# A recommendation tower on one core: layer 2 with swapped operands, layer 3 on VectorE, and a new order of the second stage

## The diff under test

- Layer 2 takes the outputs of layer 1 as weights and W_top2 as the moving operand: four matmuls of 256 columns for each tile instead of eight of 128; the samples lie on the partitions, the 256 outputs on the columns.
- VectorE then adds the bias (broadcast over the partitions by the load) and, in a second operation, takes the maximum, multiplies by W_top3 and sums the row into one column of y. The third layer's matmuls, ScalarE's part in layers 2 and 3 and the copy of y are gone.
- y is stored in four stores, one for each tile, each of 128 partitions by one element, in place of three stores from one partition.
- The second stage of the list stands in a new order.

```diff
     order.append(("compare", NL - 1, 0))
     order += [
-              ("part", NL - 2, 0), ("part", NL - 2, 1), ("part", NL - 1, 0), ("part", NL - 1, 1), ("part", NL - 2, 2),
-              ("gram", 0, (0, 4)), ("turn", 1, 2), ("bottom", 0, 0), ("part", NL - 2, 3), ("gram", 0, (4, 16)),
-              ("part", NL - 1, 2), ("part", NL - 1, 3), ("turn", 1, 3), ("gram", 0, (16, 32)), ("turn", 2, 0),
-              ("bottom", 0, 1), ("turn", 2, 1), ("turn", 2, 2), ("gram", 1, (0, 12)), ("bottom", 1, 0),
-              ("pairs", 0, 0), ("gram", 1, (12, 16)), ("turn", 2, 3), ("l1", 0, 0), ("gram", 1, (16, 32)),
-              ("l1", 0, 1), ("l1", 0, 2), ("l1", 0, 3), ("turn", 3, 0), ("gram", 2, (0, 12)), ("bottom", 1, 1),
-              ("l2", 0, 0), ("l2", 0, 1), ("pairs", 1, 0), ("gram", 2, (12, 24)), ("l1", 1, 0), ("l1", 1, 1),
-              ("turn", 3, 1), ("l1", 1, 2), ("gram", 2, (24, 32)), ("l1", 1, 3), ("l3", 0, 0), ("bottom", 2, 0),
-              ("turn", 3, 2), ("l2", 1, 0), ("bottom", 2, 1), ("turn", 3, 3), ("pairs", 2, 0), ("bottom", 3, 0),
-              ("gram", 3, (0, 16)), ("l1", 2, 0), ("l2", 1, 1), ("l1", 2, 1), ("gram", 3, (16, 32)), ("l1", 2, 2),
-              ("l1", 2, 3), ("l2", 2, 0), ("l3", 1, 0), ("bottom", 3, 1), ("pairs", 3, 0), ("l2", 2, 1), ("l1", 3, 0),
-              ("l1", 3, 1), ("l1", 3, 2), ("l1", 3, 3), ("l2", 3, 0), ("l2", 3, 1), ("l3", 2, 0), ("l3", 3, 0)]
+              ("part", NL - 2, 0), ("part", NL - 2, 1), ("part", NL - 1, 0), ("part", NL - 1, 1), ("gram", 0, (0, 8)),
+              ("turn", 1, 2), ("part", NL - 2, 2), ("turn", 1, 3), ("gram", 0, (8, 20)), ("part", NL - 2, 3),
+              ("part", NL - 1, 2), ("gram", 0, (20, 32)), ("turn", 2, 0), ("part", NL - 1, 3), ("turn", 2, 1),
+              ("bottom", 0, 0), ("gram", 1, (0, 12)), ("bottom", 0, 1), ("pairs", 0, 0), ("turn", 2, 2),
+              ("bottom", 1, 0), ("turn", 2, 3), ("gram", 1, (12, 28)), ("l1", 0, 0), ("l1", 0, 1),
+              ("gram", 1, (28, 32)), ("l1", 0, 2), ("gram", 2, (0, 8)), ("l1", 0, 3), ("gram", 2, (8, 12)),
+              ("bottom", 1, 1), ("turn", 3, 0), ("pairs", 1, 0), ("gram", 2, (12, 28)), ("l2", 0, 0), ("l1", 1, 0),
+              ("gram", 2, (28, 32)), ("turn", 3, 1), ("l1", 1, 1), ("l1", 1, 2), ("bottom", 2, 0), ("turn", 3, 2),
+              ("bottom", 2, 1), ("turn", 3, 3), ("pairs", 2, 0), ("l1", 1, 3), ("gram", 3, (0, 20)), ("l2", 1, 0),
+              ("l1", 2, 0), ("gram", 3, (20, 32)), ("l1", 2, 1), ("l1", 2, 2), ("l1", 2, 3), ("l2", 2, 0),
+              ("pairs", 3, 0), ("bottom", 3, 0), ("bottom", 3, 1), ("l1", 3, 0), ("l1", 3, 1), ("l1", 3, 2),
+              ("l1", 3, 3), ("l2", 3, 0)]
...
-        h2 = sb("h2", [128, 2, M2, LANES])
+        h2 = sb("h2", [128, H2])
+        weighted = sb("weighted", [128, H2])
         z = sb("z", [128, NF * DELTAS])
-        y = sb("y", [1, B])
+        y = sb("y", [128, TILES])
...
-            sp.dma_start(b2_sb[:], b2).then_inc(w2_in, 16)
-            sp.dma_start(w3_sb[:], w3).then_inc(w2_in, 16)
+            sp.dma_start(b2_sb[:], b2.broadcast_to([128, H2])).then_inc(w2_in, 16)
+            sp.dma_start(w3_sb[:], w3.broadcast_to([128, H2])).then_inc(w2_in, 16)
...
-            for a, b in STORES:
-                sp.wait_ge(y_ready, b)
-                sp.dma_start(out[a * LANES:b * LANES, :].rearrange("b o -> o b"),
-                             y[:, a * LANES:b * LANES]).then_inc(out_done, 16)
-            sp.wait_ge(out_done, 16 * len(STORES))
+            for t in range(TILES):
+                sp.wait_ge(y_ready, t + 1)
+                sp.dma_start(out[t * LANES:(t + 1) * LANES, :], y[:, t:t + 1]).then_inc(out_done, 16)
+            sp.wait_ge(out_done, 16 * TILES)
...
-                elif step == "l2":
-                    if t >= 2:
-                        act.wait_ge(l3_done, t - 1)
-                    if t == TILES - 1 and part == 1:
-                        continue
-                    b = bank(step, t, part)
-                    if t == 0:
-                        act.wait_ge(w2_in, 16 * 3)
-                    act.wait_ge(l2_done, M2 * t + part + 1)
-                    nc.scalar.activation(h2[:, t % 2, part, :], ring[:, b, 0:LANES], ACT.Relu,
-                                         bias=b2_sb[:, part:part + 1]).then_inc(h2_act, 1)
-                elif step == "l3":
-                    b = bank(step, t)
-                    act.wait_ge(l3_done, t + 1)
-                    nc.scalar.copy(y[0:1, t * LANES:(t + 1) * LANES], ring[0:1, b, 0:LANES]).then_inc(y_ready, 1)
...
-                elif step == "l2" and (t, part) == (TILES - 1, 1):
-                    dve.wait_ge(w2_in, 16 * 3)
-                    dve.wait_ge(l3_done, t - 1)
-                    b = bank(step, t, 1)
-                    dve.wait_ge(l2_done, M2 * t + 2)
-                    nc.vector.tensor_scalar(h2[:, t % 2, 1, :], ring[:, b, 0:LANES],
-                                            b2_sb[:, 1:2], 0.0, ALU.add, ALU.max).then_inc(h2_dve, 1)
+                elif step == "l2":
+                    if t == 0:
+                        dve.wait_ge(w2_in, 16 * 3)
+                    if t:
+                        dve.wait_ge(y_ready, t)
+                    dve.wait_ge(l2_done, t + 1)
+                    nc.vector.tensor_tensor(h2[:], ring[:, bank(step, t), 0:H2], b2_sb[:], ALU.add).then_inc(h2_biased, 1)
+                    dve.wait_ge(h2_biased, t + 1)
+                    nc.vector.scalar_tensor_tensor(weighted[:], h2[:], 0.0, w3_sb[:], ALU.max, ALU.mult,
+                                                   accum_out=y[:, t:t + 1]).then_inc(y_ready, 1)
...
                 elif step == "l2":
-                    if (t, part) != (TILES - 1, 1):
-                        wait_emptied(step, t, part)
-                    if t == 0 and part == 0:
+                    wait_emptied(step, t)
+                    if t == 0:
                         pe.wait_ge(w2_in, 16 * 3)
-                    if t < TILES - 1:
-                        turns = [(k, part) for k in range(M1)]
-                    elif part == 0:
-
-                        wait_emptied(step, t, 1)
-                        turns = [(0, 0), (1, 0), (0, 1), (1, 1), (2, 0), (3, 0)]
-                    else:
-                        turns = [(2, 1), (3, 1)]
-                    for k, m in turns:
-                        if m == 0:
-                            pe.wait_ge(h1_ready, M1 * t + k + 1)
-                        mm = nc.tensor.matmul(ring[:, bank(step, t, m), 0:LANES], w2_sb[:, k, m * 128:(m + 1) * 128],
-                                              h1[:, t % 2, k, :], start=(k == 0), stop=(k == M1 - 1))
+                    for k in range(M1):
+                        pe.wait_ge(h1_ready, M1 * t + k + 1)
+                        mm = nc.tensor.matmul(ring[:, b, 0:H2], h1[:, t % 2, k, :], w2_sb[:, k, :], start=(k == 0),
+                                              stop=(k == M1 - 1))
                     mm.then_inc(l2_done, 1)
-                elif step == "l3":
-                    wait_emptied(step, t)
-                    for k in range(M2):
-                        if t == TILES - 1 and k == 1:
-                            pe.wait_ge(h2_dve, 1)
-                        else:
-                            pe.wait_ge(h2_act, M2 * t + k + 1)
-                        mm = nc.tensor.matmul(ring[0:1, b, 0:LANES], w3_sb[:, k:k + 1], h2[:, t % 2, k, :],
-                                              start=(k == 0), stop=(k == M2 - 1))
-                    mm.then_inc(l3_done, 1)
```

More of the change, by code:

```diff
@@ L69 @@
 HL_RING = 2
-STORES = ((0, 1), (1, 2), (2, TILES))
 RAW_RING = 4
@@ L105, in work_order @@
     order += [
-              ("part", NL - 2, 0), ("part", NL - 2, 1), ("part", NL - 1, 0), ("part", NL - 1, 1), ("part", NL - 2, 2),
-              ("gram", 0, (0, 4)), ("turn", 1, 2), ("bottom", 0, 0), ("part", NL - 2, 3), ("gram", 0, (4, 16)),
-              ("part", NL - 1, 2), ("part", NL - 1, 3), ("turn", 1, 3), ("gram", 0, (16, 32)), ("turn", 2, 0),
-              ("bottom", 0, 1), ("turn", 2, 1), ("turn", 2, 2), ("gram", 1, (0, 12)), ("bottom", 1, 0),
-              ("pairs", 0, 0), ("gram", 1, (12, 16)), ("turn", 2, 3), ("l1", 0, 0), ("gram", 1, (16, 32)),
[3 rows of a table removed]
-              ("turn", 3, 2), ("l2", 1, 0), ("bottom", 2, 1), ("turn", 3, 3), ("pairs", 2, 0), ("bottom", 3, 0),
[3 rows of a table removed]
+              ("part", NL - 2, 0), ("part", NL - 2, 1), ("part", NL - 1, 0), ("part", NL - 1, 1), ("gram", 0, (0, 8)),
[10 more added lines that the diff above has]
+              ("l1", 3, 3), ("l2", 3, 0)]
     return order
 ORDER = work_order()
-USES = [s for s in ORDER if s[0] in ("turn", "pairs", "l2", "l3")]
+USES = [s for s in ORDER if s[0] in ("turn", "pairs", "l2")]
 def bank(step, i, part=0):
@@ L209, in tower @@
         w2_sb = sb("w2_sb", [128, M1, H2])
-        w3_sb = sb("w3_sb", [128, M2])
+        w3_sb = sb("w3_sb", [128, H2])
         b1_sb = sb("b1_sb", [128, M1])
```

(53 more changed lines are left out.)

## The computation

```python
# 512 samples; 26 tables of 128 columns; z: the 351 products of pairs of 27 vectors
e = jnp.stack([tbl_f[ids[:, f]] for f in range(26)], axis=1)
all_emb = jnp.concatenate([bottom[:, None, :], e], axis=1)
z = jnp.einsum('bfd,bgd->bfg', all_emb, all_emb)[:, TRIU_I, TRIU_J]
h = jnp.concatenate([z, bottom], axis=1)             # 512 x 479
h = jnp.maximum(h @ W_top1 + b_top1, 0.0)            # 512 x 512
h = jnp.maximum(h @ W_top2 + b_top2, 0.0)            # 512 x 256
y = h @ W_top3                                       # 512 x 1
```

## Where the time went without the edit

| what | before |
|---|---|
| median of the timed runs | 105.02 us |
| the profiled execution's own time | 104.85 us |
| its span | 103.1 us |
| TensorE busy (PE), matmul records | 98.4 us (95%), 1546 |
| VectorE busy (DVE) | 65.1 us (63%) |
| ScalarE busy (ACT) | 56.5 us (55%) |
| GpSimd busy (POOL) | 59.5 us (58%) |
| granted TensorE clock | full in all slices |

### One profiled run, no edit

How to read it: one execution, slowest core, us unless ns; L and a number is a source line. 1 busy time by engine, 2 the same in 40 slices (tenths; PEclk the granted TensorE clock), 3 DMA queues, 4 the chain that set the end, 5 groups by cost and what they waited for, 6 DMA issues and landing times.

```text
span 103.1 us, 3630 instructions
## 1 busy us (share of the span) xinstructions
PE 98.4 (95%) x1546; PEld 83.7 (81%) x1546; DVE 65.1 (63%) x158; ACT 56.5 (55%) x96; POOL 59.5 (58%) x63
## 2 busy tenths in 40 slices
PE   4998999999999999999989999999999999999993
PEld 4766777888888888888978978789889799988981
DVE  2499999999999999999993008309300560084000
ACT  5548859909939995993422336334264445424331
POOL 2777877777787778777777777777773000000000
PEclk9999999999999999999999999999999999999999
DMA  1989999999999989868511222221211000000000
GB/s 61 249 261 248 207 269 257 244 260 255 238 230 230 223 191 254 213 164 235 199 38 51 57 65 59 59 64 53 57 56 52 6 3 6 6 0 7 0 0 0
DMA packets 6223, 13.22 MB, mean 128 GB/s; under 512 B 2028, under 2 KB 2555, under 8 KB 6207
## 3 DMA queue, kind: packets, MB, share of 16 engines
q1 hardware_dynamic: 4246, 9.25, 35.8%
q0 software_dynamic: 1792, 3.67, 14.3%
q10 hardware_dynamic: 168, 0.07, 0.3%
HBM read 12.97 MB, written 0.01 MB: 126 GB/s over the span
## 4 chain that ended last, share of the span: by engine, by line
PE 52%; DVE 36%; issue 7%; ACT 2%; POOL 1%; ACTq 0%; POOLq 0%; DVEq 0%
DVE onehot L505 26%; PE acc L676 12%; PE acc L710 11%; DVE lo L491 9%; PE ring L731 6%; PE acc L701 4%; PE acc L641 4%; PE ring L653 4%; PE acc L613 4%; PE ring L741 2%; PE acc L571 2%; PE ring L684 2%; DVE onehot L517 1%; PE acc L585 1%; ACT far L364 1%
## 5 line engine op out<-in xcount | busy, mean ns | idle before, releaser
L333 POOL DMA_INDIRECT rows<-tbl,ids_sb x56 | 58.8, 1050 | 18.3 <-issue 16.8
L505 DVE TENSOR_SCALAR onehot<-far 125x512 fp32r<-125x512 f32 (+1 forms) x95 | 33.5, 411 | 1.3 <-ACT far L364 1.3
L613 PE MATMUL acc<-onehot,hi 125*128 125x512 f32 x84 | 23.7, 405 | 0.3 <-DVE onehot L505 0.3
L613 PE MATMUL acc<-onehot,lo 125*128 125x512 f32 x84 | 22.5, 392 | 0.1
L526 DVE COPY gram<-acc 128x432 f32<-128x432 f32 x4 | 3.7, 913 | 25.7 <-PE acc L676 25.7
L613 PEld LDWEIGHTS acc<-onehot,lo 125*128 125x128 f32 x84 | 15.7, 188 | 3.8 <-DVE lo L491 0.4
L613 PEld LDWEIGHTS acc<-onehot,hi 125*128 125x128 f32 x84 | 15.0, 188 | 4.4 <-DVE onehot L505 1.8
L350 ACT CAST hi<-raw 125x1024 fp32r<-125x1024 f32 (+1 forms) x11 | 12.0, 1087 | 11.1 <-PE acc L613 6.2
L491 DVE TENSOR_TENSOR lo<-raw,hi 125x512 fp32r<-125x512 f32 (+1 forms) x24 | 16.8, 700 | 0.0
L676 PE MATMUL acc<-emb 128*27 128x27 f32 x1024 | 13.1, 193 | 0.5
L676 PEld LDWEIGHTS acc<-emb 128*27 128x27 f32 x1024 | 10.9, 104 | 3.0 <-issue 1.4
(11 more groups left out here) (42 smaller groups left out, 80.9 us busy)
## 6 DMA issues: line engine op xcount, KB each, us to landing
raw<-tbl SPq DMA_DIRECT2D x9, 448.0 KB
raw<-tbl SPq DMA_DIRECT2D x2, 560.0 KB
ids_b<-ids SPq DMA_DIRECT2D x4, 256.0 KB, 9.2
rows<-tbl,ids_sb POOLq DMA_INDIRECT x56, 6.5
w1z<-w SPq DMA_DIRECT2D x3, 234.0 KB
w_sb<-w SPq DMA_DIRECT2D x1, 512.0 KB, 4.9
raw<-tbl SPq DMA_DIRECT2D x9, 52.0 KB
raw<-tbl SPq DMA_DIRECT2D x2, 224.0 KB
```

The lines of the kernel that those rows point to most:

```text
L333: nc.gpsimd.indirect_dma_start(out=rows[:, t, slot, :], out_offset=None, in_=tables[table], in_offset=bass.IndirectOffsetOnAxis(ap=ids_sb[ ...
L505: ins = nc.vector.tensor_scalar(onehot[:, n % OH_RING, k, of], far[:, t % FAR_RING, of], float(c), None, ALU.is_equal)
L613: mm = nc.tensor.matmul(acc[:, look_bank(t), :], part_of[:, t % HL_RING, c * D:(c + 1) * D], onehot[:, n % OH_RING, k, :], start=(half == ...
```

## On the chip

The edit cost 10.7% of the run time.

The changed kernel takes 116.71 us (median of 10 runs, 115.55 to 117.85), the kernel before 105.04 us beside it: a ratio of 1.1068, with a 95% interval of 1.1023 to 1.1112. It is slower by over 10%, where 103.7 us was forecast. The profiled execution took 114.69 us, a little less than the timed ones, and its span is 112.7 us against 103.1.

The account below looks back on a forecast made before the run. From about 52 us the kernel was taken as a single stream of TensorE work plus the tail. Gains of 2.05 us less 0.75 us lost made 1.3 us gained, to 103.7 us, range 102.9 to 104.7.

Parts of the forecast that it names:

- the last store, 128 pieces of 4 bytes, may cost 0.1 us more: At the kernel's end, storing the last column of y as 128 pieces of 4 bytes was to add perhaps 0.1 us.
- 0.45 us at the first gram: Gram of tile 0, now right behind the first halves, was to wait for ScalarE's copy (52.22 to 52.89): 0.45 us lost.
- 0.2 us at VectorE's work on the pairs of tiles 1 and 2: VectorE's pair chain, about 3.5 us, covered by only 3.3 to 3.6 us of other TensorE work: 0.2 us lost.
- The way to slower that the forecast named: Tile 3's earlier turns meet unlanded gathers and pair transposes starve TensorE: together 2 us, for 105.7 us; slower given 0.05.
- layer 3 off TensorE: Layer 3's four products, all on TensorE's stream, were to go: 2.16 us, 1.08 us of it at the end.
- the two VectorE operations: New tail after the last layer 2: 0.5 and 0.4 us for 256 columns, hand-overs 1.1 us.
- 0.2 us off layer 2: Layer 2 as 32 records of 256 columns, not 64 of 128, at 7.2 us: 0.2 us saved for fewer starts.

## Afterwards

### Why the prediction was wrong

The forecast was 103.7 us; measured were 116.71. Two of its steps failed, and together with what hangs on each they are the whole miss: with both taken out the rest of the change takes 104.05 us, 1.0 us less than the kernel before (ratio 0.9879, 0.9809 to 0.9949), and inside the range that was forecast. The main cause of the slower time is the last store, which takes 7.65 us to the end of the span in place of 1.47.

**Failed: "the last store, 128 pieces of 4 bytes, may cost 0.1 us more".** This is the main cause. From its issue to the end of the span the store took 7.65 us where the old row took 1.47, so 6.2 us more. With y turned on TensorE and stored as four rows, and nothing else changed, the kernel fell from 116.71 to 109.35 us. Measured alone, 128 pieces of 4 bytes side by side took 7.4 to 8.7 us, the same pieces 512 bytes apart 1.45 us and 128 rows of 512 bytes 1.93 to 2.69 us; the pieces side by side were carried as quickly as those apart, and only the signal of completion came late. So the cost sits in small pieces that lie next to each other in memory, which is just what a column of partitions becomes in a contiguous output. The 0.1 us was a guess: no row of the trace before had such a store, and a term without a row should have widened the range. The Trainium skill, DMA: Bandwidth & Descriptors, section Specifications, gives 512 bytes as the least transfer for full rate and says that below it the engine reads, modifies and writes. Here smallness by itself didn't cost: 4 bytes each 512 bytes apart were faster than 512 bytes each, and the measurement decides.

**Not in the sum at all: what the earlier column stores do to TensorE.** The stores of tiles 0 to 2 end nothing, and the forecast gave them no price. Yet TensorE stood for 1.20 us in gram 3, until 7.1 us after tile 0's store was issued, which is about as long as such a store takes. With both causes out and one such store put back into scratch, TensorE stood for 1.77 us at the same place and the time rose from 104.05 to 106.95 us (0.4 of these 2.9 us had arisen before that store was issued). What TensorE lacked meanwhile is open.

**Failed: the new order was priced at 0.65 us, for two waits, 0.45 us at the first gram and 0.2 us at VectorE's work on the pairs of tiles 1 and 2.** These two were right: TensorE began gram 0 at 52.91 us instead of going on at 52.47, and it waited 0.14 us ahead of the pair transpose of tile 2. What was left out is a third wait, far larger, in VectorE's own order at tile 0. In the new list the last four one-hots had come to stand behind tile 0's cut, two transposes and the pick, 3.2 us from 59.97 us on. TensorE stood for 3.62 us, and behind that the granted clock was at 0.50 from 66 to 68 us, which cost about 1.4 us more. With the last look-up's quarter put ahead of the last piece of gram 0, and the store already right, the time fell by 5.3 us (109.35 to 104.05); with the slow stores left in, by 3.5 us (116.71 to 113.17), and in that kernel's profile stretches without work of 0.91 and 0.60 us had appeared and the one in gram 3 had grown from 1.20 to 1.61 us. The way to slower that the forecast named, turns of tile 3 that meet rows not yet gathered and pair transposes that starve TensorE, 2 us together, didn't happen: no turn waits in the chain, and the only wait at a pair transpose is the 0.14 us.

**Held: layer 3 off TensorE.** Its 16 records were 2.14 us of the chain before and are gone.

**Held: the two VectorE operations.** 0.42 and 0.43 us for 128x256, where 0.5 and 0.4 were estimated from 128 columns in 0.35 us and 512 in 0.67 us. From the end of layer 2 to the store's issue the tail went from 1.90 to 1.02 us.

**Missed slightly: 0.2 us off layer 2.** Eight records of 256 columns took 1.92 us in tiles 0 and 1 and 1.73 in tiles 2 and 3, 7.3 us in all, against 7.2 us from the old price of 1.35 us for 12 records. The columns streamed are the same, and nothing is saved.

Not settled: with both causes out, the chain still has stretches in grams 0 and 1 in which TensorE waits for nothing visible (0.62 and 0.27 us), against none over 0.1 us before. They differ between kernels (0.91 and 0.60 us with the order alone put right, 0.79 and 0.37 us with the store alone, none over 0.1 us inside these grams in the changed kernel), and their cause is open.

### What to carry to other kernels

- Storing one value per partition into a contiguous output is dear at the end of a kernel, 7.65 us here, and can cost time in the middle as well; a transpose to rows costs 0.66 us with its copy and brings the store back to 1.6 us.
- When one list orders several engines, walk it once for every engine. A step moved forward for TensorE moves VectorE's share of it too, and a long wait-and-compute chain (here 3.2 us) in front of a short operation that TensorE needs is a stall of that length, with the clock's fall on top.
- A good change can hide under a bad detail: swapping the operands and taking layer 3 off TensorE with a new order gains 1.0 us here once two details are put right, and the same edit as first written loses over 11.

### What the runs showed of the hardware

- A store of 128 pieces of 4 bytes takes 7.4 to 8.7 us side by side and 1.45 us at 512 bytes apart; 128 rows of 512 bytes take 1.9 to 2.7 us. The DMA engines carry both kinds of small pieces within 1.7 us of the issue and then carry nothing; side by side, the completion is what comes late.
- A slow store of 512 bytes in all, which nothing waited for, made TensorE stand for 1.2 to 1.8 us in four kernels, until 7.1 to 7.9 us after the store's issue. A transfer of 16 KB of the kind "instruction" that began in that stretch took 3.4 us in place of about 1; how the two hang together is open.
- The granted TensorE clock fell behind a gap of 3.6 us: 0.82 in the mean from 64 to 66 us, where work had begun again at 64.13, 0.50 (1.2 GHz) from 66 to 68 and full from 70 on. In the execution of the kernel with the store alone put right, with a gap of 3.74 us ending at 65.50, it was 0.66 from 64 to 66, 0.50 until 70 and full from 72 on. So the price of the gap was paid after it, and differed between these two executions.
